# A graph network's edge scatter: edges on 128 partitions instead of 125

## What was changed

The first 53,120 edges lie on 128 partitions in 415 columns; the last 5 edges lie in a column of their own on partitions 0 to 4. So there are 416 columns. All tensors of the binning get 128 partitions, and the unused lanes of the last column hold a source that falls into no bin. Rounds 1 to 16 scatter 25 columns each, the last one 15 columns and the one of 5 rows. The ends of the 5 edges are loaded by two more DMAs, their attributes by one more.

```diff
 E = 53125
-EC = E // P
+EP = 128
+EM = E // EP
+ER = E - EM * EP
+EC = EM + 1
 EU = 25
...
-    onehot = st.sb("onehot", [P, max(B * C, room)])
+    onehot = st.sb("onehot", [EP, max(B * C, room)])
...
-    attr = a["edge_attr_32"].rearrange("(p c) f -> p c f", c=EC)
+    attr = a["edge_attr_32"][0:EP * EM, :].rearrange("(p c) f -> p c f", c=EM)
+    attr_rest = a["edge_attr_32"][EP * EM:E, :]
...
-    ROUNDS = EC // EU
+    ROUNDS = EM // EU + 1
+    LAST = EM - (ROUNDS - 1) * EU
...
-        pay = st.sb("pay", [P, 2, EU, PAY])
-        ids = st.sb("ids", [P, 2, EU], I32)
+        pay = st.sb("pay", [EP, 2, EU, PAY])
+        ids = st.sb("ids", [EP, 2, EU], I32)
...
-            sp.dma_start(src_i[:, :], a["src"].rearrange("(p c) -> p c", c=EC)).then_inc(s_edges, 16)
-            sp.dma_start(dst_i[:, :], a["dst"].rearrange("(p c) -> p c", c=EC)).then_inc(s_edges, 16)
+            for ends_of, name in ((src_i, "src"), (dst_i, "dst")):
+                sp.dma_start(ends_of[:, 0:EM], a[name][0:EP * EM].rearrange("(p c) -> p c", c=EM)).then_inc(s_edges, 16)
+            sp.wait_ge(s_none, 2)
+            for ends_of, name in ((src_i, "src"), (dst_i, "dst")):
+                sp.dma_start(ends_of[0:ER, EM:EC], a[name][EP * EM:E].unsqueeze(1)).then_inc(s_edges, 16)
...
-                sp.dma_start(pay[:, b, :, 0:AT], attr[:, bass.ds(n * EU, EU), :]).then_inc(s_attr[b], 16)
+                if isinstance(n, int) and n == ROUNDS - 1:
+                    sp.dma_start(pay[:, b, 0:LAST, 0:AT], attr[:, n * EU:EM, :]).then_inc(s_attr[b], 16)
+                    sp.dma_start(pay[0:ER, b, LAST, 0:AT], attr_rest).then_inc(s_attr[b], 16)
+                else:
+                    sp.dma_start(pay[:, b, :, 0:AT], attr[:, bass.ds(n * EU, EU), :]).then_inc(s_attr[b], 16)
...
-                for u in range(EU):
-                    gp.indirect_dma_start(g["slots"], bass.IndirectOffsetOnAxis(ap=ids[:, b, u:u + 1], axis=0),
-                                          pay[:, b, u, :], None).then_inc(s_scat[b], 16)
+                for u in range(w):
+                    lanes = ER if ending and u == LAST else EP
+                    gp.indirect_dma_start(g["slots"], bass.IndirectOffsetOnAxis(ap=ids[0:lanes, b, u:u + 1], axis=0),
+                                          pay[0:lanes, b, u, :], None).then_inc(s_scat[b], 16)
...
         def _(v):
-            v.wait_ge(s_edges, 32)
+            v.memset(src_i[:, EM:EC], N).then_inc(s_none, 1)
+            v.memset(dst_i[:, EM:EC], 0).then_inc(s_none, 1)
+            v.wait_ge(s_edges, 64)
```

More of the change, by code:

```diff
@@ L46 @@
 EPS = 1e-5
-assert T * P == N and EC * P == E and EC % (2 * EU) == EU and ET % 4 == 0
+assert T * P == N and 0 < ER < EP and EM // EU == 16 and ET % 4 == 0
 assert (E + T * (SLOT - 1)) // SLOT <= ET and (N * TOPK + NE * (SLOT - 1)) // SLOT == FT
@@ L154, in bins_buffers @@
 def bins_buffers(st, B, C, room=0):
-    onehot = st.sb("onehot", [P, max(B * C, room)])
+    onehot = st.sb("onehot", [EP, max(B * C, room)])
     return dict(
-        onehot_flat=onehot, onehot=onehot[:, 0:B * C].rearrange("p (b c) -> p b c", b=B), cum=st.sb("cum", [P, B, C]), cnt=st.sb("cnt", [P, B + 1]),
-        part=st.sb("part", [P, B]), tot=st.sb("tot", [P, B]), toti=st.sb("toti", [P, B], I32),
-        pad=st.sb("pad", [P, B]), start=st.sb("start", [P, B + 1]), posf=st.sb("posf", [P, C]),
+        onehot_flat=onehot, onehot=onehot[:, 0:B * C].rearrange("p (b c) -> p b c", b=B), cum=st.sb("cum", [EP, B, C]), cnt=st.sb("cnt", [EP, B + 1]),
+        part=st.sb("part", [EP, B]), tot=st.sb("tot", [EP, B]), toti=st.sb("toti", [EP, B], I32),
+        pad=st.sb("pad", [EP, B]), start=st.sb("start", [EP, B + 1]), posf=st.sb("posf", [EP, C]),
         done=st.sem("bin_done"), counted=st.sem("bin_counted"), summed=st.sem("bin_summed"))
@@ L167, in bins_vector @@
     oh, cum, cnt, done = k["onehot"], k["cum"], k["cnt"], k["done"]
-    v.tensor_tensor(oh[:, :, :], bin_of.unsqueeze(1).broadcast_to([P, B, C]),
-                    number[0:P, 0:B].unsqueeze(2).broadcast_to([P, B, C]), ALU.is_equal).then_inc(done, 1)
+    v.tensor_tensor(oh[:, :, :], bin_of.unsqueeze(1).broadcast_to([EP, B, C]),
+                    number[0:EP, 0:B].unsqueeze(2).broadcast_to([EP, B, C]), ALU.is_equal).then_inc(done, 1)
     v.wait_ge(done, 1)
-    v.tensor_tensor_scan(cum[:, :, :].rearrange("p b c -> p (b c)"), one[0:P, 0:1].broadcast_to([P, B * C]),
+    v.tensor_tensor_scan(cum[:, :, :].rearrange("p b c -> p (b c)"), one[0:EP, 0:1].broadcast_to([EP, B * C]),
                          oh[:, :, :].rearrange("p b c -> p (b c)"), 0.0, ALU.mult, ALU.add).then_inc(done, 1)
@@ L180, in bins_vector @@
     v.wait_ge(k["summed"], 1)
-    v.tensor_scalar(k["toti"][:, :], psum[0:P, B:2 * B], float(SLOT - 1), None, ALU.add).then_inc(done, 1)
+    v.tensor_scalar(k["toti"][:, :], psum[0:EP, B:2 * B], float(SLOT - 1), None, ALU.add).then_inc(done, 1)
     v.wait_ge(done, 5)
@@ L188, in bins_vector @@
     v.wait_ge(done, 8)
-    v.tensor_tensor_scan(k["start"][:, 1:B + 1], one[0:P, 0:1].broadcast_to([P, B]), k["pad"][:, :], 0.0,
+    v.tensor_tensor_scan(k["start"][:, 1:B + 1], one[0:EP, 0:1].broadcast_to([EP, B]), k["pad"][:, :], 0.0,
                          ALU.mult, ALU.add).then_inc(done, 1)
     v.wait_ge(done, 9)
-    v.tensor_tensor(k["tot"][:, :], psum[0:P, 0:B], k["start"][:, 0:B], ALU.add).then_inc(done, 1)
+    v.tensor_tensor(k["tot"][:, :], psum[0:EP, 0:B], k["start"][:, 0:B], ALU.add).then_inc(done, 1)
     v.wait_ge(done, 10)
@@ L234, in bins_tensor @@
     pe.wait_ge(k["counted"], 1)
-    pe.matmul(psum[0:P, 0:B], before[0:P, 0:P], k["part"][:, :], start=True, stop=True)
-    pe.matmul(psum[0:P, B:2 * B], ones[0:P, 0:P], k["part"][:, :], start=True, stop=True).then_inc(k["summed"], 1)
+    pe.matmul(psum[0:EP, 0:B], before[0:EP, 0:EP], k["part"][:, :], start=True, stop=True)
+    pe.matmul(psum[0:EP, B:2 * B], ones[0:EP, 0:EP], k["part"][:, :], start=True, stop=True).then_inc(k["summed"], 1)
 def tile_of(x, t):
@@ L308, in front @@
     with Stage(nc, "A") as st:
[L309 to L313, removed]
+        src_i = st.sb("src_i", [EP, EC], I32)
+        dst_i = st.sb("dst_i", [EP, EC], I32)
+        src_f = st.sb("src_f", [EP, EC])
+        own = st.sb("own_tile", [EP, EC])
+        ends = st.sb("ends", [EP, EC, 2], I32)
         k = bins_buffers(st, T, EC, ET * (T - 1))
[L315 to L318, removed]
+        pos_i = st.sb("pos_i", [EP, EC], I32)
+        lane_i = st.sb("lane_i", [EP, EC], I32)
+        tile_i = st.sb("tile_i", [EP, EC], I32)
+        row_i = st.sb("row_i", [EP, EC], I32)
         narrow = st.sb("narrow", [1, ET])
@@ L347, in front @@
         c0_row = st.sb("c0_row", [1, D])
-        x1 = k["cum"][:, :, :].rearrange("p b c -> p (b c)")[:, 0:T * D].rearrange("p (t f) -> p t f", f=D)
+        x1 = k["cum"][0:P, :, :].rearrange("p b c -> p (b c)")[:, 0:T * D].rearrange("p (t f) -> p t f", f=D)
         mv1 = st.sb("mv1", [P, T, 2])
@@ L357, in front @@
         gT = st.sb("gT", [128, 2, MC, P])
-        s_edges, s_w, s_x, s_wm = st.sem("edges"), st.sem("weights"), st.sem("x_loaded"), st.sem("mix_weights")
+        s_none, s_edges, s_w, s_x, s_wm = st.sem("no_edges"), st.sem("edges"), st.sem("weights"), st.sem("x_loaded"), st.sem("mix_weights")
         s_const, s_ones = st.sem("const"), st.sem("ones")
@@ L445, in scatter @@
                 wait_count(gp, s_scat[b], r * (16 * EU))
-                gp.tensor_copy(pay[:, b, :, AT:PAY].bitcast(I32), ends[:, bass.ds(n * EU, EU), :]).then_inc(s_ends, 1)
-                gp.tensor_copy(ids[:, b, :], row_i[:, bass.ds(n * EU, EU)]).then_inc(s_ends, 1)
+                ending = isinstance(n, int) and n == ROUNDS - 1
+                w = LAST + 1 if ending else EU
+                gp.tensor_copy(pay[:, b, 0:w, AT:PAY].bitcast(I32), ends[:, bass.ds(n * EU, w), :]).then_inc(s_ends, 1)
+                gp.tensor_copy(ids[:, b, 0:w], row_i[:, bass.ds(n * EU, w)]).then_inc(s_ends, 1)
                 gp.wait_ge(s_ends, n * 2 + 2)
-                gp.wait_ge(s_attr[b], r * 16 + 16)
+                gp.wait_ge(s_attr[b], r * 16 + (32 if ending else 16))
                 gp.sem_inc(s_go, 1)
-                for u in range(EU):
-                    gp.indirect_dma_start(g["slots"], bass.IndirectOffsetOnAxis(ap=ids[:, b, u:u + 1], axis=0),
-                                          pay[:, b, u, :], None).then_inc(s_scat[b], 16)
+                for u in range(w):
+                    lanes = ER if ending and u == LAST else EP
+                    gp.indirect_dma_start(g["slots"], bass.IndirectOffsetOnAxis(ap=ids[0:lanes, b, u:u + 1], axis=0),
+                                          pay[0:lanes, b, u, :], None).then_inc(s_scat[b], 16)
             over_rounds(gp, scatter, ROUNDS // 2, 2, ROUNDS % 2)
-            gp.wait_ge(s_scat[0], (ROUNDS // 2 + 1) * 16 * EU)
+            gp.wait_ge(s_scat[0], ROUNDS // 2 * 16 * EU + 16 * (LAST + 1))
```

## The computation

```python
# x: (3125, 256); src, dst: (53125,); edge_attr_32: (53125, 32)
e = exp(leaky_relu(el[src] + er[dst], negative_slope=0.2))   # layer 0
rowsum = segment_sum(e, src, num_segments=N)
w = e / maximum(rowsum, EPS)[src]
heads = [segment_sum(w[:, hd:hd+1] * x[dst], src, num_segments=N) for hd in range(H)]
...
time_feat = relu(edge_attr @ W_time.T + b_time)              # layer 1
sums = segment_sum(time_feat, src, num_segments=n)
counts = segment_sum(ones(time_feat.shape[0]), src, num_segments=n)
```

## Where the time went without the edit

| what | value |
|---|---|
| time, median of 3 runs | 2892.63 us (2892.4 to 2894.81) |
| span of the profiled execution | 2893.0 us |
| TensorE (PE) busy | 2098.6 us, 73% |
| GpSimd (POOL) busy | 1346.4 us, 47% |
| VectorE (DVE) busy | 1108.3 us, 38% |
| ScalarE (ACT) busy | 658.3 us, 23% |
| line of the scatter (L452) on POOL, 425 instructions | 517.3 us busy, 152.5 us idle just before them |
| line of the gather (L788) on POOL, 440 instructions | 468.4 us busy, 140.3 us idle just before them |

### Profiler output for the unedited kernel

One profiled execution on the slowest core, in us unless ns is written; L12 is line 12 of the kernel. 1 busy time (PEld: TensorE's weight loads), 2 busy tenths in 40 slices (PEclk: granted clock), 3 DMA queues, 4 the chain that ended last, 5 costly groups with the idle time before them and its releaser, 6 DMA issues. The chain is left out here.

```text
span 2893.0 us, 39935 instructions
## 1 busy us (share of the span) xinstructions
PE 2098.6 (73%) x10473; PEld 1585.8 (55%) x10474; DVE 1108.3 (38%) x2771; ACT 658.3 (23%) x2059; POOL 1346.4 (47%) x1299
## 2 busy tenths in 40 slices
PE   0276688200699999996449999967887499999940
PEld 0243477100466666664449999964465377777730
DVE  8611211000576766667642222226745311111112
ACT  0020133000222222223103333324432122222210
POOL 1877777777677777776460000017514500000036
PEclk9975699655799999998559999988986599999975
DMA  6122221221222222222341111125202300100113
GB/s 206 29 44 36 36 35 32 33 36 17 71 48 54 53 45 53 46 53 17 99 137 37 36 36 36 36 62 164 76 0 80 110 29 29 33 31 31 33 53 92
DMA packets 195778, 157.82 MB, mean 55 GB/s; under 512 B 103611, under 2 KB 169938, under 8 KB 195600
## 3 DMA queue, kind: packets, MB, share of 16 engines
q1 hardware_dynamic: 138430, 105.40, 12.3%
q0 software_dynamic: 54048, 51.00, 9.4%
q10 hardware_dynamic: 3250, 0.85, 0.1%
HBM read 100.60 MB, written 55.85 MB: 54 GB/s over the span
## 5 line engine op out<-in xcount | busy, mean ns | idle before, releaser
L452 POOL DMA_INDIRECT slots<-A_pay,A_ids x425 | 517.3, 1217 | 152.5 <-issue 143.8
L788 POOL DMA_INDIRECT D_hg<-table,D_pay x440 | 468.4, 1065 | 140.3 <-issue 133.6
L872 PE MATMUL bank<-D_val,D_hot 128*125 128x325 f32 x880 | 277.7, 438 | 2.3 <-DVE D_val L823 2.3
L1513 PE MATMUL bank<-W_w_in,E_xT 128*128 x896 | 268.9, 453 | 0.2 <-issue 0.2
L1605 POOL COPY C_ids<-slot 125x2 int32 (+1 forms) x25 | 6.6, 264 | 489.9 <-ACTq L108 489.7
L833 DVE TENSOR_TENSOR G_agg<-G_agg,bank 125x325 f32 x440 | 215.8, 491 | 45.1 <-DVE G_agg L833 21.8
L1403 PEld LDWEIGHTS bank<-E_xT,E_w 128*128 128x128 f32 x1792 | 210.5, 193 | 2.8
L1403 PE MATMUL bank<-E_xT,E_w 128*128 128x128 f32 x1792 | 210.7, 276 | 0.0
L1513 PEld LDWEIGHTS bank<-W_w_in,E_xT 128*128 128x128 f32 x896 | 166.5, 191 | 78.3 <-issue 2.6
L1416 PE MATMUL bank<-M_w_out,E_hT 128*128 x896 | 202.8, 379 | 0.8 <-DVE E_y L1438 0.8
L1699 POOL MEMSET K_dots<- 128x512 f32 x1 | 0.5, 525 | 422.0 <-POOLq L112 422.0
(11 more groups left out here) (329 smaller groups left out, 3584.0 us busy)
## 6 DMA issues: line engine op xcount, KB each, us to landing
E_xt<-xs SPq DMA_DIRECT2D x112, 128.0 KB, 2.0
ys<-E_y SPq DMA_DIRECT2D x112, 128.0 KB, 1.7
W_w_in<-in_L_ffn_w_T SPq DMA_DIRECT2D x32, 341.0 KB
W_w_in<-in_L_ffn_W_T SPq DMA_DIRECT2D x16, 512.0 KB
M_w_out<-in_L_ffn_W_T SPq DMA_DIRECT2D x8, 1024.0 KB
slots<-A_fill SPq DMA_DIRECT2D x8, 935.0 KB
D_pay<-slots SPq DMA_DIRECT2D x110, 68.0 KB, 1.9
xs<-A_blank SPq DMA_DIRECT2D x16, 448.0 KB, 6.5
```

What stands on the lines that cost most here:

```text
L452: gp.indirect_dma_start(g["slots"], bass.IndirectOffsetOnAxis(ap=ids[:, b, u:u + 1], axis=0), pay[:, b, u, :], None).then_inc(s_scat[b], 16)
L788: gp.indirect_dma_start(hg[:, b, j, :], None, g["table"], bass.IndirectOffsetOnAxis(ap=pay[:, b, j, AT + 1:PAY].bitcast(I32), axis=0)).the ...
L872: pe.matmul(bank[4 + j][0:P, 0:VW], hot[:, b % VR, j, :], val[:, b % VR, j, :], start=True, stop=True).then_inc(s_main, 1)
L1513: mm = pe.matmul(HB[n][:, 0:half], xT[:, b, c, :], w_in["t"][:, bass.ds(e * KC + c, 1), n * half:(n + 1) * half].rearrange("p o f -> p (o ...
```

## Forecast, written ahead of the run

The prediction took GpSimd's chain of scatters to bound the first stage: 633 - 525 = 108 us less, against an estimated 1 us of delay from two small loads, gave 2785 us, range 2772 to 2805 us.

## Timing with the edit

The kernel now needs 4.1% less time.

The changed kernel takes 2771.75 us (2768.68 to 2773.35, 4 runs) against 2892.52 us (also 4 runs); the ratio is 0.959, with a 95% interval of 0.9575 to 0.9604. That is 120.8 us less. The span of its profiled execution is 2768.5 us.

A forecast was written before the change was run, and what follows sets the result against it.

The forecast's parts named there:

- The scatters end the stage: First stage: GpSimd's scatter chain sets the end; its gains move everything behind one for one, until about 200 us are won.
- A scatter of 128 rows takes 0.96 us: GpSimd's scatters in the first stage: 0.96 + 0.30 = 1.26 us each for 128 rows, against 1.49 us before.
- The size of a row: Indirect DMAs in the trace: row size does not explain the price; 125 rows cost as much at 1 KB as at 136 bytes.
- The sum of the scatters: First stage, GpSimd: 633 us of scatters before, 525 us after, so 108 us less.
- the copies between rounds and one disturbed scatter of 11 us: First stage's scatter chain: the remaining 30 us of the 663 us, which stay.
- The start: Before the first scatter: two small loads delay the binning by 1 us; its 2% saving from fewer columns is hardly seen.
- The strongest way to the other side: First stage: duration follows rows (1.22 us for 128), loads delay the first scatter 8 us or more: 2900 us; slower: chance 0.02.

## Review

### Why the prediction was right, and which of its terms were off

The main cause: GpSimd's time per scatter fell from 1.190 to 0.958 us because each scatter has 128 rows instead of 125, and the chain of scatters ends the first stage. With this alone, in the old layout of 125 partitions and 425 columns, the kernel took 2789.36 instead of 2891.41 us, 102 of the 120.8 us. With this alone undone in the changed kernel (125 rows in the new layout, the edges of three partitions left out), it took 2874.0 us, again 102 us from the 2771.75 us. The 19 us that the rows alone do not bring are about the 17.4 us that the new layout won with scatters of 125 rows: 9 scatters fewer, and a first scatter that starts 5.9 us earlier.

Point by point:

- *The scatters end the stage, and what they win moves everything behind them one for one, until some 200 us are won.* Right. The next stage began 116.67 us earlier, and the kernel ended 120.8 us earlier in the medians. VectorE still waits 97.50 us at the barrier, so the dense work has not become the limit.
- *A scatter of 128 rows takes 0.96 us, by the rows of other indirect DMAs in the trace, and the next follows 0.30 us later.* Right: 0.958 and 0.30 us. The size of a row had been ruled out from the trace, since 125 rows of 1 KB cost as much as 125 rows of 136 bytes. The price came by analogy; why 128 is cheaper than 125 the prediction did not say. A run of the changed kernel with 22 different numbers of rows showed it: the time follows the size of one share, if the rows are dealt in equal shares, as many as the largest divisor of their number up to 16. 125 rows make 5 shares of 25 (1.18 us); 128 rows 16 of 8 (0.99 to 1.01 us there, 0.958 us in the changed kernel); 127 rows one of 127 (2.55 us); 126 rows 14 of 9 (0.97 us). The DMA packets are cut the same way: a scatter of 125 rows has 5 packets of 3400 bytes, which are 25 rows of 136, and one of 128 rows has 16 of 1088 bytes, which are 8 rows. The Trainium skill, page DMA: Bandwidth & Descriptors, section "Why a DMA increments its semaphore by 16 and not by 1", states that rule for the number of engines (127 partitions give 1, 100 give 10). The trace agrees with it in the durations and in the packets; the records do not name the engine of a packet. Why the time of GpSimd's own instruction follows the largest share is not shown.
- *The sum of the scatters: 108 us less.* Close. From the first scatter's start to the last one's end, 109.5 us were won. 9 scatters fewer at 1.26 us are 11 us of it, the rest is the price of the others; the copies between rounds and one disturbed scatter of 11 us, some 30 us in all, stayed as forecast.
- *The start: the two small loads of the last 5 edges' ends delay the binning by about 1 us, and its 2% fewer columns are hardly seen by the first scatter.* Wrong, in sign and size: the first scatter started at 61.65 instead of 67.55 us, 5.9 us earlier, and no row had given the 1 us. The prediction counted the loads that are added and left out those that are reshaped. The first scatter waits last for the load of the attributes, whose packets ran until 65.8 us before and until 60.1 us after. The layout does it: with 128-row scatters in the old layout the start stayed at 67.5 us, with 125-row scatters in the new layout it was 61.7 us. The loads of the edges' ends show the same: those onto 125 partitions had packets from 1.78 to 6.99 us, those of the same size onto 128 partitions from 1.84 to 3.54 us. Between 1.8 and 2.9 us, when that queue moved the ends of the edges alone, their packets took 30.9% of the time of 16 engines before and 88.6% after. By the same rule of the Trainium skill a load onto 125 partitions runs on 5 engines and one onto 128 on 16. The 30.9% fits 5 of 16. No run changed one load alone, so how the 5.9 us divide among them is open.
- *The predicted time of 2785 us, range 2772 to 2805 us.* The time lies 13 us below it, on the lower edge of the range (2771.75 us). The step that carries the forecast was right, but the smaller misses all fell on the same side; that they went no further than the edge was luck. 5.9 us of this, and the 1 us of forecast delay, are the start; 1.5 us the scatters; 1.3 us the shorter way from the last scatter to the next stage. That way goes with the new layout, whose last scatter has 5 rows: with scatters of 125 rows in it, it was 3.57 us, and with 128 rows in the old layout 4.42 us. The other 4.1 us are the difference between the 116.67 us at the start of the next stage and the 120.8 us of the medians. The same difference was +1.2 us in the run with the old layout and 128 rows, and -2.8 us in the one with the new layout and 125 rows; runs of one kernel differ by 5 to 10 us, so it is not resolved. The two profiled executions are 124.5 us apart (spans of 2893.0 and 2768.5 us). Of the 7.8 us that this adds behind the start of the next stage, 1.4 us had come by the first scatter of 125 rows of 1 KB, which started at 1411.8 and 1293.7 us, 5.1 us more by the last of them (2284.5 and 2161.3 us) and 1.3 us by the end. What causes them is not shown.

The strongest way to the other side, a duration that grows with the rows and extra loads that hold the first scatter back by 8 us, is refuted: three rows more made the scatter 0.23 us shorter, and the first scatter started 5.9 us earlier.

### What to carry to other kernels

Where GpSimd's indirect DMAs are the chain that ends a stage, look at the number of rows in one of them. In the scatters measured here, what counts is that number over its largest divisor up to 16, and a large prime such as 127 costs most (2.55 us against 0.99 us for 120). Adding rows that go to spare lines is enough for most of the gain (102 of 120.8 us here), so try it before a new layout. And compare instructions of the same kind with other counts in the same trace: that gave the price of 0.96 us here before anything was run.

### What was not expected of the hardware

The price of a scatter depends less on its number of rows than on how that number divides: 5 rows cost 0.86 us, 128 rows 0.96 us, 125 rows 1.19 us, 127 rows 2.55 us. And loads onto 128 partitions were there sooner than loads of the same size onto 125: the packets with the ends of the edges ended 3.54 us after the start of the profiled span instead of 6.99 us, with two DMAs more.
